# Layers of attention on two batches: the first half-layer takes up the other batch's tail at places counted two higher

**Profile.** The page is one execution under the profiler, slowest core; times in us unless marked ns, Lnnn a source line. Parts: engine busy times, 40 slices in busy tenths (PEclk is TensorE's granted clock), DMA queues, the critical chain, the costliest instruction groups (busy, mean ns, idle before and its releaser), DMA issues.

```text
span 1033.0 us, 17498 instructions
## 1 busy us (share of the span) xinstructions
PE 981.7 (95%) x6769; PEld 580.0 (56%) x6769; DVE 644.1 (62%) x1310; ACT 582.6 (56%) x881; POOL 615.1 (60%) x530
## 2 busy tenths in 40 slices
PE   8899998899999999999999999999999999999978
PEld 5655555645456655546555665555655566455537
DVE  4766661467665585775856558567585756865553
ACT  3465545355766457664566646666466664666433
POOL 5224232156676667695766666759667566675732
PEclk9899999989999999999999999999999999999999
DMA  3230101000022000011001110000000000000000
GB/s 93 71 111 24 34 34 41 1 2 1 1 72 72 1 1 2 1 42 41 2 1 40 34 40 1 2 1 1 1 2 1 31 1 2 1 2 11 1 1 11
DMA packets 14098, 21.42 MB, mean 21 GB/s; under 512 B 1856, under 2 KB 11680, under 8 KB 13344
## 3 DMA queue, kind: packets, MB, share of 16 engines
q1 hardware_dynamic: 12864, 19.77, 6.3%
q10 hardware_dynamic: 1056, 0.52, 0.2%
q0 software_dynamic: 96, 0.00, 0.1%
HBM read 17.67 MB, written 0.52 MB: 18 GB/s over the span
## 4 chain that ended last, share of the span: by engine, by line
PE 69%; DVE 18%; ACT 5%; POOL 3%; issue 3%; DMA 1%; SPq 0%; POOLq 0%; DVEq 0%; ACTq 0%
PE ps L2045 12%; PE ps L2028 11%; DVE mcol L1347 4%; PE ps L2004 4%; PE ps L1680 4%; PE ps L1961 3%; PE ps L1990 3%; PE ps L1816 2%; PE ps L1779 2%; PE ps L1548 2%; PE ps L1536 2%; PE ps L1511 2%; PE ps L1783 2%; PE ps L2064 2%; PE ps L1963 2%
## 5 line engine op out<-in xcount | busy, mean ns | idle before, releaser
L1347 DVE TENSOR_REDUCE mcol<-ps 128x2 f32<-128x1024 f32 x192 | 232.7, 1212 | 137.0 <-PE ps L2004 135.8
L960 ACT ACTIVATE room<-ps 128x1024 f32<-128x1024 f32 x192 | 196.6, 1024 | 204.4 <-PE ps L2028 106.2
L604 POOL TENSOR_TENSOR Psum<-Psum,room 128x1024 f32<-128x1024 f32 x94 | 223.4, 2377 | 29.6 <-ACT room L960 26.4
L2045 PE MATMUL ps<-room,V 128*32 128x512 f32 x1536 | 193.2, 598 | 0.0
L600 POOL TENSOR_TENSOR Psum<-room 128x1024 f32<-128x1024 f32 x48 | 114.0, 2375 | 131.9 <-PE ps L2064 103.7
L2028 PE MATMUL ps<-QK,KD 64*128 64x512 f32 x576 | 100.8, 428 | 4.0 <-ACT room L960 3.8
L2028 PE MATMUL ps<-QK 64*128 64x512 f32 x576 | 103.3, 409 | 0.0
L2004 PE MATMUL ps<-QK 64*128 64x512 f32 x384 | 83.5, 429 | 6.9 <-DVE mcol L1347 6.6
L2045 PEld LDWEIGHTS ps<-room,V 128*32 128x32 f32 x1536 | 40.2, 109 | 70.0 <-issue 61.1
L2028 PEld LDWEIGHTS ps<-QK 64*128 64x128 f32 x576 | 50.7, 185 | 38.5 <-issue 29.4
L726 ACT ACTIVATE room<-ps 128x1024 f32<-128x1024 f32 (+2 forms) x48 | 42.4, 883 | 51.8 <-PE ps L1536 51.7
(11 more groups left out here) (250 smaller groups left out, 1887.0 us busy)
## 6 DMA issues: line engine op xcount, KB each, us to landing
wraw<-in_w_attn SPq DMA_DIRECT2D x3, 1024.0 KB, 6.0
wx<-in_w_cross SPq DMA_DIRECT2D x3, 1024.0 KB, 7.7
room<-in_w_attn SPq DMA_DIRECT2D x3, 1024.0 KB, 5.7
wc<-in_w_ctx SPq DMA_DIRECT2D x3, 768.0 KB, 5.9
wf<-in_w_ff SPq DMA_DIRECT2D x3, 768.0 KB, 5.7
QK<-hTl SPq DMA_DIRECT2D x32, 64.0 KB, 2.0
wqk<-in_w_qk SPq DMA_DIRECT2D x8, 129.0 KB, 2.3
wf<-in_w SPq DMA_DIRECT2D x1, 768.0 KB, 7.7
```

The lines of the kernel that those rows point to most:

```text
L604: ins = pool.tensor_tensor(Psum[:, :, :], Psum[:, :, :], Pt[:, c % 2, s, :, :], ALU.add)
L960: act.activation(Pt[:, c % 2, s, :, :], ps[:, S0:S0 + 2, :], ACT.Exp, scale=SCALE).then_inc(s_exp, 1)
L1347: dve.tensor_reduce(mcol[:, :, t], ps[:, M0:M0 + 2, :], X, ALU.max, negate=True).then_inc(d_max, 1)
L2045: mm = pe.matmul(ps[own, O_BANK, :], V[:, c % 2, s, own], Pt[:, c % 2, s, j // 2, :], start=s == 0, stop=s == TB - 1)
```

**Old kernel.**

| what | value |
|---|---|
| median of 3 runs | 1035.52 us (1035.42 to 1035.72) |
| profiled execution, its own time | 1034.74 us |
| span of the profile | 1033.0 us |
| PE busy | 981.7 us (95%) |
| DVE busy | 644.1 us (62%) |
| POOL busy | 615.1 us (60%) |
| ACT busy | 582.6 us (56%) |
| chain that ended last, by engine | PE 69%; DVE 18%; ACT 5%; POOL 3%; issue 3% |

**Computes.**

```python
# layer 0 (heads of 8, causal), then its cross-attention and an MLP of 512 with gelu
x = x + causal_attention(ln(x, ln1)) @ proj_w + proj_b
x = x + cross_attention(ln(x, ln2), ctx) @ out_w + out_b
x = x + gelu(ln(x, ln3) @ mlp1_w + mlp1_b) @ mlp2_w + mlp2_b

# layers 1, 2, 3 (DIM=128, HEADS=16, DHEAD=64, FF_HID=512)
h = _ln(x, g1, be1)
x = _attn(h, h, Wq1, Wk1, Wv1, Wo1, bo1) + x          # softmax(q k^T / 8) v, 512 keys
h = _ln(x, g2, be2)
x = _attn(h, context, Wq2, Wk2, Wv2, Wo2, bo2) + x    # 32 keys
h = _ln(x, g3, be3)
y = h @ Wp + bp
a, gate = (y[..., :FF_HID], y[..., FF_HID:])
x = a * jax.nn.gelu(gate, approximate=False) @ W2 + b2 + x
```

**Modification.**

`AHEAD = 2` is added to n in the first half-layer (g == 0) on all four engines. A piece of the tail, and of `fold_context(0)`, with place p is therefore taken up where p - 2 was taken before: half a couple sooner. Nothing is computed that was not computed before. The prologue and the other five half-layers keep their order.

```diff
--- before.py
+++ after.py
@@ -288,6 +288,7 @@
             return B * FC + h * 2 * FC + (j // 2) * 4 + 2 * value + j % 2 + 1
 
         FIRST = -B
+        AHEAD = 2
         NEXT_WEIGHTS = ((), (), (), (0, 1), (2, 3), (4, 5), (6, 7), ())
         FIRST_GATE_BANK = (F0, F1, M0, M0 + 1)
         LAST = HALVES - 1
@@ -650,7 +651,7 @@
                 l, b = layer_of(g), batch_of(g)
                 fill = ahead if g == 0 else Filler(*([zero_blocks(l)] if b == 0 else []), tail(g - 1))
                 for i in range(PAIRS):
-                    c, n = g * PAIRS + i, i * PLACES
+                    c, n = g * PAIRS + i, i * PLACES + (AHEAD if g == 0 else 0)
                     fill.upto(n + 0.5)
                     fill.upto(n + 1)
                     key_sum(c, 1)
```

**Forecast.** The prediction took PE to bound the first half-layer, with 6.3 us of waits. Old and new waits summed to near 0, plus half a microsecond of clock gain, for 1035.0 us, range 1032.4 to 1037.6 us.

**After the run.** Run time stayed within half a per cent, up by 0.25%.

The changed kernel took 1036.98 us (median of 20 runs, 1033.43 to 1040.64) and the kernel before, beside it, 1035.18 us (20 runs, 1030.22 to 1037.05). The medians differ by 1.80 us. The recorded ratio, which is not the quotient of the two medians (that is 1.0017), is 1.0025 with a 95% interval of 1.0013 to 1.0037: slower by 1.3 to 3.8 us, in the middle 2.6 us. The profiled execution took 1036.97 us, its span is 1035.2 us.

What follows compares the result with a forecast made beforehand.

Steps and rivals of the forecast that it cites:

- The bound: First half-layer: PE bounds the kernel, waiting 6.3 us in all; only such waits and the clock can change.
- The likeliest case: Whole kernel: no change beyond 0.2%, with a forecast time of 1035.0 us and chance 0.46.
- The burst: New DVE work in couple 1, between row maxima of rounds 2 and 3: the transposition waits some 1.5 us.
- The strongest way to the other side: Couples 1 and 2: DVE burst and POOL normalisations each cost PE 1.5 us, no old wait goes; 1038.5 us.
- the old waits: PE's present waits around the bursts of couples 1 and 2, about 1.6 us, should shrink.
- the two waits behind gelu: PE's waits on exponentials from two pairs of gelu in rounds 3 and 1, which exchange positions; counted as 0.
- the sum of the waits is near 0: First half-layer: the new wait of some 1.5 us against about 1.6 us of present waits that should shrink.
- The gain by the clock: Low clock between 202 and 236 us: PE may keep a fuller clock; half a microsecond of gain.

Runs made afterwards that it cites:

- run 4: The changed kernel itself, unaltered, measured again beside the kernel before: 1037.04 us (12 runs), ratio 1.0020 (1.0001 to 1.0039).

**Why the prediction was wrong: half of the new waits were not in the sum.**

**The main cause.** The change slowed the kernel (1036.98 us against 1035.18 us, ratio 1.0025, 1.0013 to 1.0037) because it moved the tail's pieces against the rounds of the main work, and PE, the tensor engine, waits more: 7.64 us of idle time in the first half-layer instead of 5.66 us, repeated as 7.67 us in a second profile, with the half-layer 2.48 us longer in the first. At equal mean clock (0.993) the changed kernel's span was 1034.3 to 1035.5 us in 12 runs and that of the kernel before 1032.9 to 1034.0 us in 4, so the loss is not the clock's. The largest piece is one wait of 1.79 us before the transposition of couple 2's row maxima: between the maxima of rounds 2 and 3 DVE has 7 us of other work, 4.8 us of the tail's (three centres, first sums) and 2.3 us of the main work's (inverse sums). PE gets from the products of round 2 (225.83 us) to the point at which it could transpose (233.96 us) in 8.1 us, 0.36 us of it another wait, and DVE is ready only at 235.69 us. With 4.28 us of useless DVE work added to that burst PE's waits there grew by 4.28 us and the kernel took 1042.69 us; with the same work at places where DVE had been idle it took 1036.69 us, like the changed kernel. With the move limited to the first two couples the idle time was 7.20 us and the kernel took 1036.91 us.

**The bound was right.** PE sets the pace of the half-layer, and only waits and clock could change. The range, 1032.4 to 1037.6 us, holds the measured 1036.98 us. The predicted 1035.0 us was half a microsecond below the kernel before; measured was a rise clear of noise, so the direction was wrong. The likeliest case, no change beyond 0.2%, was missed by little: the ratio says 0.25%, with 0.13% still in its interval.

**The burst was right, a little small.** The prediction read from the order of the code that the transposition would wait some 1.5 us; it waits 1.79 us. The strongest way to the other side had a second such wait, on POOL's normalisations, and the old waits left in place, for 1038.5 us; no wait of PE on POOL stands in the half-layer after the change, and the old waits did go.

**The old waits went as counted.** About 1.6 us were to shrink; 0.59 + 0.60 + 0.43 = 1.62 us are gone. (They stood in couples 2 and 3; the prediction had put them in 1 and 2.) That the two waits behind gelu exchange their rounds at no cost was right as well: 0.69 and 0.86 us against 0.87 and 0.69 us. Each comes from a table load on ACT before gelu and one behind it, 1.28 us each in this trace. The Trainium skill, "ScalarE: Activation LUTs", section "What ACT_TABLE_LOAD costs", gives about 1283 ns for such a load, and the trace agrees; of the further 1380 ns of drain that it adds, nothing shows here, for the load starts 0.02 us behind the last gelu and the exponential 1.30 us behind the load's start.

**The step that failed** is "the sum of the waits is near 0"; it came to 1.98 us. It weighed the one new wait against all the old ones and left out five small new ones: 0.36 us for the second centre, 0.67 us for the layer norm, 0.25 and 0.24 us on exponentials, 0.30 us before another transposition, together 1.82 us. That of the layer norm could have been read from the trace before: from the last cross-attention product to the transposition lies a chain over DVE (addition and statistics, 2.0 us), POOL (1.7 us) and ACT (1.65 us), 5.9 us in the trace after. Before, the two rounds between them lasted 7.5 us; moved by two rounds, the chain met the two lighter rounds of a couple, some 5.2 us, and stood out by 0.67 us.

**The gain by the clock did not come.** Half a microsecond was counted for a fuller clock. The clock averaged 0.97 over the half-layer before and after. It read lower at 202 to 236 us in the one profile before; in the profile after, that stretch was at full clock and another, behind the context's products, was at half. One profile's place of a low clock was taken for a property of the order. Over many runs both kernels have the same median clock, 0.993. With the context's products back at their old places half clock came behind them again, and the kernel still took 1036.78 us, with 7.69 us of idle time.

**What stays open.** With the second centre moved out of the burst the kernel took 1035.53 us, with 6.76 us of idle time. At equal clock that is 1.7 us (1.3 to 2.1 us) less than the changed kernel, but the waits fell by only 0.9 us; the other 0.8 us has no cause on record. The mean clock is a rough measure here: four runs of the kernel before at 0.991 are shorter (1032.8 to 1033.1 us) than its nine at 0.992 (1033.1 to 1035.2 us). And 0.50 us of the longer half-layer is PE busy time (127.16 against 126.66 us). A second profile of the changed kernel has 126.95 us, and over the profiles of all variants this time runs from 125.29 us at a granted clock of 0.99 to 128.37 us at 0.96, so it may be the clock of one execution; only one profile of the kernel before is there to tell.

**What to carry to other kernels.**

Where two streams of work are woven on several engines, moving one of them "sooner" changes for each piece which round it meets; check every chain that crosses engines (here VectorE, GpSimd, ScalarE, then TensorE) against the length of the new rounds, not only the largest burst, and add up all the small waits before they are set against the old ones. Where VectorE stood idle until the next product came, 4 us more cost nothing; in a burst that the tensor engine already waited for, the same 4.28 us cost 4.28 us. When two orders differ by 0.2%, compare runs at equal mean clock. Don't expect a gain or a loss by the clock from where it was low in one profile.

**What the runs showed of the hardware.**

The scatter of this kernel on one core goes with the granted clock. The changed kernel's 20 runs reach from a span of 1031.7 us at a mean clock of 0.996 to 1038.8 us at 0.988, with 1035.2 us at 0.993 and 1037.2 us at 0.990 in between. In stretches of half clock (1.2 of 2.4 GHz) a product of 512 columns starts every 0.42 us instead of every 0.23 us. Some follow waits of PE: in the second profile of the change the clock fell at 213 us, behind the waits of couple 0 (the last ended at 212.24 us), and at 240 us, behind the wait of 1.80 us. In the first profile of the same program the same waits were followed by full clock. Others follow no wait: half clock came behind the context's 96-row products in the first profile of the change (304 to 311 us, where PE had not waited since 294.55 us), and in the kernel before from 230 to 234 us, where PE had not waited since 211.82 us; it had just run 4 us of cross-attention scores, half of them products with a single row. So half clock also came in a stretch in which PE was never idle by the profile.

The Trainium skill, "TensorE: Matmul & The Clock Gate", Part 1, says of a kernel's start that the number of products run at the low clock differs from run to run of the same kernel. In the two profiles of one program here the low stretches differ in the middle of the kernel too.
